# A third PSUM bank for the first 117 units of a state-space scan, and another schedule for splitting the shared weights

## The diff under test

Until unit 117 the units go round three banks (psA0, psA1 and psS0), afterwards round the two of psA. ScalarE writes decays three units ahead instead of two. VectorE scans unit g+1 ahead of the product of unit g. The weights are split every fifth unit; the high parts are stored from ScalarE's DMA queue, one unit after the split; the raw columns of the first eight pairs come in by one transfer of 1 KB lines for each pair instead of two of 512 B lines, and the rows of the others by one instead of two. TensorE waits for 117 carries before it first writes psS.

```diff
--- before.py
+++ after.py
@@ -359,6 +359,7 @@
 NU = NS * DT
 U_RING, PR_RING = 6, 5
 U_LEAD = 5
+WIDE = 117
 
 J = FC + 1
 BT = 4
@@ -375,7 +376,7 @@
 B_FREE, C_FREE = 45, 51
 FIRST = min(T_AT)
 END = (NCH + 1) * NU
-SPLIT = 6
+SPLIT = 5
 W1_RING, W2_RING, HB_RING, HH_RING = 3, 3, 8, 4
 FEW = NU + FC + 21 * CT
 
@@ -459,6 +460,30 @@
 
             return hb[:, i % 4 * 2:i % 4 * 2 + 2, :]
 
+        def bank(g):
+
+            if g < WIDE:
+                return (psA + psS[0:1])[g % 3]
+            return psA[(g - WIDE) % 2]
+
+        def split_rows(i, part):
+
+            return ws_d[2 * i:2 * i + 2, :, part, :].rearrange("j p x -> p j x")
+
+        def raw_columns(i):
+
+            return raw_pair(i).rearrange("p o x -> p (o x)").rearrange("p (a c) -> p a c", a=DT)
+
+        def raw_view(i):
+
+            if i >= FC // 2:
+                return raw_pair(i).rearrange("p o (a f) -> p o a f", a=DT)
+            return raw_pair(i).rearrange("p o x -> p (o x)").rearrange("p (a o f) -> p o a f", a=DT, o=2)
+
+        def split_view(a, i):
+
+            return halves(a, i).rearrange("p o (a f) -> p o a f", a=DT)
+
         def halves(a, i):
 
             return a[:, i % 2 * 2:i % 2 * 2 + 2, :]
@@ -521,19 +546,18 @@
 
             def load_raw(i):
                 after(sp, s_wl, i - 3)
-                for o in range(2):
-                    if i < FC // 2:
-                        f = (2 * i + o) * P
-                        sp.dma_start(raw_pair(i)[:, o, :].rearrange("p (a f) -> p a f", a=DT),
-                                     w["sw1"].rearrange("(a p) f -> p a f", p=P)[:, :, f:f + P]).then_inc(s_wr[i % 4], 16)
-                    else:
-                        r = (2 * i + o - FC) * P
-                        sp.dma_start(raw_pair(i)[:, o, :], w["sw2"][r:r + P, :]).then_inc(s_wr[i % 4], 16)
-
-            def store_split(i, part, done, stored, a):
-                sp.wait_ge(done, i + 1)
-                sp.dma_start(ws_d[2 * i:2 * i + 2, :, part, :].rearrange("j p x -> p j x"), halves(a, i).bitcast(F32))\
-                    .then_inc(stored[i % 2], 16)
+                if i < FC // 2:
+                    f = 2 * i * P
+                    sp.dma_start(raw_columns(i), w["sw1"].rearrange("(a p) f -> p a f", p=P)[:, :, f:f + 2 * P])\
+                        .then_inc(s_wr[i % 4], 16)
+                else:
+                    r = (2 * i - FC) * P
+                    sp.dma_start(raw_pair(i), w["sw2"][r:r + 2 * P, :].rearrange("(o p) d -> p o d", p=P))\
+                        .then_inc(s_wr[i % 4], 16)
+
+            def store_lo(i):
+                sp.wait_ge(s_wl, i + 1)
+                sp.dma_start(split_rows(i, 1), halves(hl, i).bitcast(F32)).then_inc(s_wls[i % 2], 16)
 
             def rows(a, c, t):
                 return a[c * CH + t * P:c * CH + (t + 1) * P, :]
@@ -571,10 +595,8 @@
                 if g == 20:
                     sp.wait_ge(early["s_last"][0], NCH // 2 * 16)
                     sp.wait_ge(early["s_last"][1], NCH // 2 * 16)
-                if g % SPLIT == 4 and g // SPLIT < FC:
-                    store_split(g // SPLIT, 0, s_wh, s_whs, hh)
                 if g % SPLIT == 0 and 0 < g // SPLIT <= FC:
-                    store_split(g // SPLIT - 1, 1, s_wl, s_wls, hl)
+                    store_lo(g // SPLIT - 1)
                     if g // SPLIT + 3 < FC:
                         load_raw(g // SPLIT + 3)
                 if g % NS == 2 and 0 < g // NS < PASSES - 1:
@@ -607,16 +629,21 @@
 
         @block.scalar
         def _(act):
+            def keep(g):
+                k = g % NU
+                act.wait_ge(s_pd, g + 1)
+                nc.scalar.copy(carry[:, k:k + 1], bank(g)[:, CH - 1:CH]).then_inc(s_cd, 1)
+
             def decay(g):
-                s, n, old = g // NS, g % NS, g - 2
+                s, n, old = g // NS, g % NS, g - (3 if g < WIDE + 2 else 2)
                 if n == 0:
                     loaded(act, s)
+                if g == WIDE + 2:
+                    keep(old - 1)
                 if old >= 0:
-                    k = old % NU
-                    act.wait_ge(s_pd, old + 1)
-                    nc.scalar.copy(carry[:, k:k + 1], psA[g % 2][:, CH - 1:CH]).then_inc(s_cd, 1)
+                    keep(old)
                     act.wait_ge(s_cd, old + 1)
-                nc.scalar.activation(psA[g % 2][:, :], dts[s % 2][:, :], ACT.Exp,
+                nc.scalar.activation(bank(g)[:, :], dts[s % 2][:, :], ACT.Exp,
                                      scale=A_neg[:, s % DT, n:n + 1]).then_inc(s_dA, 1)
 
             def take(s):
@@ -690,11 +717,16 @@
             act.wait_ge(s_c0, 1)
             decay(0)
             decay(1)
+            decay(2)
             def split_hi(i):
-                act.wait_ge(s_wr[i % 4], (i // 4 + 1) * 32)
+                act.wait_ge(s_wr[i % 4], (i // 4 + 1) * 16)
                 after(act, s_whs[i % 2], i // 2 * 16)
                 after(act, s_wl, i - 1)
-                nc.scalar.copy(halves(hh, i), raw_pair(i)).then_inc(s_wh, 1)
+                nc.scalar.copy(split_view(hh, i), raw_view(i)).then_inc(s_wh, 1)
+
+            def store_hi(i):
+                act.wait_ge(s_wh, i + 1)
+                act.dma_start(split_rows(i, 0), halves(hh, i).bitcast(F32)).then_inc(s_whs[i % 2], 16)
 
             def static_hi():
                 act.wait_ge(s_stat, 5 * 16)
@@ -705,7 +737,9 @@
 
             for g in range(END):
                 s, n, c, k = g // NS, g % NS, g // NU, g % NU
-                if g + 2 < UNITS:
+                if g + 3 < WIDE + 2:
+                    decay(g + 3)
+                elif WIDE + 2 <= g + 2 < UNITS:
                     decay(g + 2)
                 if g == 6:
                     static_hi()
@@ -714,6 +748,8 @@
                     nc.scalar.mul(b2bc[:, :], b2bc[:, :], SHARE).then_inc(s_b02, 1)
                 if g % SPLIT == 2 and g // SPLIT < FC:
                     split_hi(g // SPLIT)
+                if g % SPLIT == 3 and g // SPLIT < FC:
+                    store_hi(g // SPLIT)
                 if n == 0 and 0 < s <= PASSES:
                     take(s - 1)
                 if c > 0:
@@ -746,19 +782,19 @@
             dve.wait_ge(s_c0, 1)
 
             def recur(g):
-                k, q = g % NU, g % 2
+                k, a = g % NU, bank(g)
                 dve.wait_ge(s_dA, g + 1)
                 dve.wait_ge(s_u, g + 1)
                 if g >= NU:
                     dve.wait_ge(s_cd, g - NU + 1)
-                nc.vector.tensor_tensor_scan(psA[q][:, :], psA[q][:, :], u[g % U_RING][:, :],
+                nc.vector.tensor_tensor_scan(a[:, :], a[:, :], u[g % U_RING][:, :],
                                              carry[:, k:k + 1], ALU.mult, ALU.add).then_inc(s_h, 1)
 
             def weigh(g):
                 dve.wait_ge(s_h, g + 1)
                 after(dve, s_y, g - PR_RING + 1)
                 C_in(dve, g)
-                nc.vector.tensor_tensor(pr[g % PR_RING][:, :], psA[g % 2][:, :], C_of(g), ALU.mult)\
+                nc.vector.tensor_tensor(pr[g % PR_RING][:, :], bank(g)[:, :], C_of(g), ALU.mult)\
                     .then_inc(s_pd, 1)
 
             def stats(c, t):
@@ -839,8 +875,14 @@
                     for t in range(CT):
                         stats_x1(c - 1, t)
                     aggregate_x1(c - 1)
-                if g < UNITS:
-                    recur(g)
+                if g <= WIDE:
+                    if g == 0:
+                        recur(0)
+                    recur(g + 1)
+                    weigh(g)
+                elif g < UNITS:
+                    if g > WIDE + 1:
+                        recur(g)
                     weigh(g)
 
         @block.gpsimd
@@ -896,7 +938,7 @@
             def split_lo(i):
                 pool.wait_ge(s_wh, i + 1)
                 after(pool, s_wls[i % 2], i // 2 * 16)
-                nc.gpsimd.tensor_tensor(halves(hl, i), raw_pair(i), halves(hh, i).bitcast(F32), ALU.subtract)\
+                nc.gpsimd.tensor_tensor(split_view(hl, i), raw_view(i), split_view(hh, i).bitcast(F32), ALU.subtract)\
                     .then_inc(s_wl, 1)
 
             def load_w1(n):
@@ -1012,6 +1054,8 @@
             def down(b, j):
                 if j == 0:
                     after(pe, s_yev, b * BT)
+                    if b == 0:
+                        pe.wait_ge(s_cd, WIDE)
                     pe.wait_ge(s_h0, b + 1)
                     for t in range(BT):
                         last = nc.tensor.matmul(psS[t][:, :], hh0[:, t * P:(t + 1) * P], L2[:, :], start=True, stop=False)
```

## What the kernel has to compute

```python
xp = ln(x) @ W_x                                   # 64 low-rank columns, 16 of B, 16 of C
dt = softplus(xp[:, :64] @ W_dt + b_dt)
A  = -exp(A_log)
for each token t:
    h = exp(dt[t, :, None] * A) * h + (dt[t] * x[t])[:, None] * B[t]     # 512 x 16
    y[t] = h @ C[t]
x = x + ln(y + x * D_skip)
...
sh  = gelu(xt @ sw1 + sb1) @ sw2 + sb2 + gelu(xt @ swd) @ swu            # xt = ln(x)
out = top-2 of 8 experts (capacity 640) + 0.2 * sh
x = x + ln(out)
```

## The kernel as it stood

| what | value |
|---|---|
| time, median of 3 | 3399.89 us (3395.9 to 3401.99) |
| profiled execution, its own time | 3400.93 us |
| its span | 3399.2 us |
| busy over the span | PE 91%, DVE 54%, ACT 48%, POOL 41% |
| DMA queue of SyncE (q1) | 209104 packets, 273.30 MB |
| scan, L754 | x512, mean 1283 ns |
| product with C, L761 | x512, mean 692 ns |
| drive, L855 | x512, mean 1355 ns |
| decay, L619 | x512, mean 692 ns |
| split, low part, L899, from 215 to 440 us | x12, mean 2348 ns |
| split, high part, L697, from 215 to 440 us | x11, mean 1030 ns |

### One profiled run, no edit

How to read it: one execution, slowest core, us unless ns; L and a number is a source line. 1 busy time by engine, 2 the same in 40 slices (tenths; PEclk the granted TensorE clock), 3 DMA queues, 4 the chain that set the end, 5 groups by cost and what they waited for, 6 DMA issues and landing times.

```text
span 3399.2 us, 42977 instructions
## 1 busy us (share of the span) xinstructions
PE 3107.5 (91%) x15139; PEld 2542.5 (75%) x15139; DVE 1826.7 (54%) x2476; ACT 1636.5 (48%) x2978; POOL 1384.4 (41%) x1367
## 2 busy tenths in 40 slices
PE   6455798989889899999999999999999999999997
PEld 3243577777777777788888888888888888888886
DVE  7798989998898995451331331322313313313345
ACT  8654676676667665352342432433423423324343
POOL 2287797988878795311111121021111111211224
PEclk9755799999999999999999999999999999999999
DMA  8949688696968866930330320422312303204354
GB/s 262 304 151 256 176 231 217 201 267 181 261 187 237 214 196 194 271 111 19 81 75 13 104 60 12 120 38 50 99 23 75 78 16 97 65 10 115 75 186 158
DMA packets 277800, 466.31 MB, mean 137 GB/s; under 512 B 31073, under 2 KB 106545, under 8 KB 277586
## 3 DMA queue, kind: packets, MB, share of 16 engines
q1 hardware_dynamic: 209104, 273.30, 27.5%
q0 software_dynamic: 66720, 189.87, 21.1%
q10 hardware_dynamic: 1762, 0.40, 0.1%
HBM read 366.33 MB, written 97.16 MB: 136 GB/s over the span
## 4 chain that ended last, share of the span: by engine, by line
PE 53%; DVE 2%; DMA 2%; issue 1%; ACT 1%; POOL 0%; SPq 0%; POOLq 0%; DVEq 0%; ACTq 0%
PE c_psH L1986 26%; PE c_psY L2027 25%; PE c_psT L1977 1%; DMA out<-d_y 1%; DMA raw<-in_w 1%; PE c_psY L2023 0%; DVE yst L1690 0%; DVE hl L1710 0%; ACT h L1443 0%; DVE hl L1715 0%; DVE wgt L1879 0%; PE c_psT L2086 0%; DVE hh L1709 0%; DMA d_x1p<-x_d 0%; ACT h L1445 0%
## 5 line engine op out<-in xcount | busy, mean ns | idle before, releaser
L1715 DVE TENSOR_TENSOR hl<-h,hh 128x512 fp32r<-128x512 f32 (+1 forms) x400 | 242.9, 607 | 1180.1 <-ACT hh L1447 1179.7
L1445 ACT ACTIVATE h<-c_psH,biases 128x512 f32<-128x512 f32 (+1 forms) x400 | 248.2, 621 | 1040.1 <-PE c_psH L1986 1028.0
L855 POOL TENSOR_TENSOR u<-dtxs,Bt 128x512 f32<-128x512 f32 x512 | 673.4, 1355 | 161.7 <-DVE b_psA L754 147.8
L754 DVE TENSOR_TENSOR_SCAN b_psA<-b_psA,b_few,u 128x512 f32<-128x512 f32 x512 | 657.0, 1283 | 59.3 <-ACT b_psA L619 58.8
L972 PE MATMUL b_psY<-ident,pr 128*128 128x128 f32 x2048 | 348.9, 309 | 208.9 <-DVE pr L761 189.4
L2027 PE MATMUL c_psY<-W2h,hh 128*128 128x512 f32 x1344 | 535.2, 398 | 3.5 <-DVE hl L1715 2.9
L2027 PE MATMUL c_psY<-W2l,hh 128*128 128x512 f32 x1344 | 525.5, 391 | 0.0
L2027 PE MATMUL c_psY<-W2h,hl 128*128 128x512 f32 x1344 | 524.7, 390 | 0.0
L1523 POOL DMA_INDIRECT xrow<-xt_d,slot_lists x80 | 84.7, 1059 | 1052.1 <-PE c_psT L1977 600.3
L972 PEld LDWEIGHTS b_psY<-ident,pr 128*128 128x128 f32 x2048 | 267.9, 157 | 293.5 <-DVE pr L761 239.7
L761 DVE TENSOR_TENSOR pr<-b_psA,Ct 128x512 f32<-128x512 f32 x512 | 354.3, 692 | 19.5 <-DMA Ct<-bc_d 1.8
(11 more groups left out here) (267 smaller groups left out, 5598.9 us busy)
## 6 DMA issues: line engine op xcount, KB each, us to landing
w<-ws_d POOLq DMA_DIRECT2D x224, 512.0 KB, 6.9
raw<-in_w SPq DMA_DIRECT2D x256, 256.0 KB, 2.8
Bt<-bc_d SPq DMA_DIRECT2D x64, 512.0 KB, 14.6
Ct<-bc_d SPq DMA_DIRECT2D x64, 512.0 KB, 18.8
xn<-in_x SPq DMA_DIRECT2D x8, 1024.0 KB, 6.7
xT_d<-xnT SPq DMA_DIRECT2D x8, 1024.0 KB, 12.6
dt_d<-a_dt SPq DMA_DIRECT2D x8, 1024.0 KB, 8.6
dtx_d<-a_dx SPq DMA_DIRECT2D x8, 1024.0 KB, 8.7
```

The lines of the kernel that those rows point to most:

```text
L754: nc.vector.tensor_tensor_scan(psA[q][:, :], psA[q][:, :], u[g % U_RING][:, :], carry[:, k:k + 1], ALU.mult, ALU.add).then_inc(s_h, 1)
L855: nc.gpsimd.tensor_tensor(u[g % U_RING][:, :], dtx[s % 2][:, :], Bt[n // TG][:, n % TG, :], ALU.mult)\
L1445: nc.scalar.activation(h32[:, 0:n * P], psH[j % 2][:, 0:n * P], ACT.Gelu, bias=b1[:, j - 1:j])
L1715: nc.vector.tensor_tensor(hl[j % 2][a], h32[a], hh[j % 2][a].bitcast(F32), ALU.subtract)\
```

## Forecast, written ahead of the run

VectorE was taken to set the pace in units 0 to 117. Pace 13 us, plus 4 from fewer waits, minus 5 for traffic beside the tables, made 12 us: 3387 us, 3377 to 3399 in 8 of 10 cases.

## Timing with the edit

New time over old: 0.9968, so close to no change.

The changed kernel takes 3389.1 us (median of 7 runs, 3386.13 to 3396.51). The kernel before, run beside it, takes 3399.89 us (median of 7 as well, 3395.03 to 3406.42): ratio 0.9968, 95% interval 0.9959 to 0.9978, so 7.5 to 13.9 us faster. The profiled execution took 3390.23 us, its span 3388.4 us.

The account below looks back on a forecast made before the run.

Parts of the forecast that it names:

- The pace: VectorE, units 0 to 117: scan overlapped by 0.08 us too, pair about 1.81 us instead of 1.92, 13 us off.
- The waits: VectorE waiting for ScalarE's decays, 9.1 us: 4 us back from slack and queue, 5 us lost to traffic beside tables.
- The prediction's way to the other side: From 260 to 340 us full DMA holds back tables, 9.1 us stall doubles without overlap: 3408 us; slower by over 0.2%: 0.09.
- The 1 KB lines: Loads of the first eight pairs of weights, where DMA has room: 0 us gained.
- GpSimd: Five products of 1.28 us and one split subtraction stay under 9.05 us, barely.
- What follows unit 117: Behind unit 117 nothing changes and units are bound by number, so the 12 us gain carries to the end.
- The sum: Whole kernel: 13 + 4 - 5 = 12 us gained, 3387 us; faster by over 0.2% given 0.70.

## Review

### Why the prediction was right in its mechanism, and where two of its terms were off

**The main cause.** The kernel is faster because VectorE scans unit g+1 ahead of the product of unit g, so that no instruction directly follows the one whose result it reads; the pair of scan and product takes 1.78 us instead of 1.92 (means of units 20 to 60: 1.778 and 1.925). Over 116 units that is 17 us, of which 10.8 arrive in the time. The order and the third bank alone, with the old split, took 3389.26 us (ratio 0.9975 to the kernel before), as much within the intervals as the whole change with 3389.1 (0.9968); the full change without the order took 3401.53 us (ratio 1.0004) beside 3398.97 before. Both parts are needed: the order with two banks took 3482.16 us, 2.83 us a unit, because each decay then waits for the product to leave its bank; three banks without the order gained nothing.

**The pace.** The prediction took the 0.08 us by which a product ran under what followed it, supposed the same for the scan, and came to 0.11 us a unit and 13 us in all. Direction and mechanism held; the term was too small by 4 us. A product that need not wait for the scan ahead of it starts 0.09 us before that scan's end, where it had started 0.03 after it: 0.12 us. The next scan starts 0.02 us earlier behind the product too, which the prediction did not have. Why the product leaves that much earlier no run shows.

The Trainium skill (VectorE: DVE Perf Modes, section "The DRAIN you can't avoid") says that the next operation does not start until the pipe is empty, that a next operation which is not held back starts earlier, and that a semaphore after each operation costs nothing extra, measured there on a row of copies. Here a wait does cost: behind the same scan of 1.28 us a product that waits for it starts after 1.31 us, and one whose wait is already met after 1.19. The earlier start agrees with the sentence on operations that are not held back; for a semaphore on the instruction just before, the measurement here decides.

**The waits.** The prediction set 4 us back, from the slack of the third bank and the high parts leaving SyncE's queue, against 5 us lost to more traffic beside the tables (the rows of B and C that SyncE loads for the second chunk): together a loss of 1 us. That step failed in its size. Between units 64 and 92 the kernel lost 8.4 us against the kernel before, since VectorE stood still for 15.7 us in one piece (the halt). The waits for decays that were to shrink went from 9.1 to 21.0 us. The slack showed no gain: with the new schedule and the old order, three banks took 3401.53 us and two took 3398.54, with 12.0 and 16.5 us of waits for decays, and one unit of slack is 1.8 us against a halt of 15.7.

The halt comes from the split beside the tables. With no pair split in units 45 to 66 the kernel took 3375.97 us, 13 us less than the full change; the longest wait for a decay fell from 15.7 to 3.3 us, and VectorE's busy time from 260 to 300 us rose from 31.04 to 39.97. This edit moved the split's transfers and its work on ScalarE and GpSimd together. That the transfers are what counts is read from the traces: GpSimd did nothing for 15.24 us of the halt, waiting for a store that took 22.8 us to land, and one pair's work is 1.03 and 2.35 us. It is not that the low parts stand in SyncE's queue: with their stores moved to ScalarE's queue GpSimd's wait for them vanished, but VectorE waited 12.6 us for tables and GpSimd 13.5 us for an input, and the kernel took 3387.13 us, the same within the intervals.

Most of the loss is there without the new schedule. Units 64 to 92 took 15.7 us more than the pace alone would in the kernel before, 22.0 with the order and the bank and the old split, and 24.1 with the full change; these are single executions. The schedule alone took 3398.54 us (ratio 1.0002). So the faster pace is what meets the same late transfers sooner, and the schedule adds at most some 2 us.

The prediction's way to the other side let more stores double the stall of 9.1 us and came to 3408 us (3399.89 and 9.1 are 3409). The stall did more than double, to 21.0 us, but the overlap, which that case had left out, was there.

The Trainium skill (DMA: Bandwidth & Descriptors, section "Issuing engines are not separate DMA queues") says that transfers issued by different engines end up on the same 16 DMA engines and interleave there; the two waits that took the place of the one agree.

**The 1 KB lines** were put at nothing, and the schedule that holds them gained nothing; their own part was not tried. **GpSimd** was said to stay under five units' time: its drives and subtractions did not limit the pace before the tables, as units 20 to 60 ran at 1.78 us each.

**What follows unit 117.** The gain was taken as carried to the end. It was 9.2 us at unit 116, of which 0.6 is only that the scan now stands ahead of a product, and 8.0 at the last scan, in one execution of each kernel; the medians differ by 10.8, and the profiled executions by 10.7. The last 2.7 us of this came in the part with the experts, which is unchanged. That part took 2086.9 us in the profiled execution of the kernel before and 2084.1 after the change; with the new schedule alone, which gains nothing, it took 2084.3. So I take it for a difference between single executions; it was not tested by itself.

**The sum** was 13 + 4 - 5 = 12 us and 3387 us; measured 3389.1. That it came out so near is luck: two errors, 4 us too little for the pace and 7 too little for the halt, took most of each other away.

### What to carry to other kernels

Where one engine alternates two kinds of instructions and one kind reads the result of the one just before, put an independent one between them, and count what buffer this takes: the order without the third bank cost 83 us, the third bank without the order brought nothing. When an engine is made faster, look for the next transfers that it will meet: if they come at their own time, it only waits longer for them. Here it helped to take other work out of that stretch: with seven pairs of the split moved 22 units later the kernel took 13 us less than with the change alone, so 23.5 us less than before. Moving the low parts' stores to another queue changed who waited and left the time as it was.

### What the runs showed of the hardware

On VectorE a product that waits for the scan just before it began 0.03 us after that scan's end before the change, and 0.04 with three banks in the old order; one that waits for an older scan began 0.09 us before it.

SyncE spent 0.37 us on most issues of a 512 KB store and up to 6.51 us on one while the tables were being loaded, and its later issues stood behind it. The delay goes with SyncE's queue, and busy DMA engines alone do not make it: ScalarE's 16 issues of such stores took 0.37 to 0.42 us in the changed kernel. With the low stores on ScalarE's queue, one of them was issued at 290.40 in 0.37 us, inside an issue of SyncE that took 4.63 us. A short issue is no quick transfer; the store that held GpSimd was issued in 1.90 us and took 22.8 us to land.
